# Routed experts: resident weights with a per-block copy, blocks of 256 rows, and a new row order

## The diff under test

A block has 256 rows in place of 512. The block counts become 85 (parts of 23, 23 and 39) in L0f and 53 (23, 15 and 15) in L1m. The parts of L0f change from 16, 32, 16 to 16, 16, 32 tiles, and 32 in place of 24 of its tiles are mixed late, in L1a. All experts' weights are loaded once into a tile WA; for each block VectorE reads the expert's offset into a register and copies its weights (624 or 642 elements a partition) from WA into WB, two blocks ahead. On a partition now lie two neighbouring rows of the sorted buffer, where before four rows 128 apart did. The gather ring has 2 buffers in place of 4, and the places of the tail and side steps between blocks are set anew.

```diff
+BLOCK = 256
-LATER, LATE_FIRST = 24, 32
+LATER, LATE_FIRST = 32, 40
...
-            PARTS = (16, 32, 16) if gated else (32, 16, 16)
+            PARTS = (16, 16, 32) if gated else (32, 16, 16)
...
+            RING, WR = 2, 4 if gated else 3
...
-            NB_ = [(top * n * P - NE) // BATCH + NE for n in PARTS]
+            NB_ = [(top * n * P - NE) // BLOCK + NE for n in PARTS]
...
-                at = max(at, first[p] + ((10, 4)[p - 1] if gated else 3))
+                at = max(at, first[p] + (5 if gated else 3))
...
-                    at += (2.5 if p == 1 else 2) if gated else 2
+                    at += 3.5 if gated else 3
...
-            side_after = dict(zip(free[0:14:2] + free[14:], range(NBATCH))) if gated else {}
+            side_after = dict(zip(free[::2], range(NBATCH))) if gated else {}
...
-            XB, WB, YB = mem.sb("XB", [P, 4, TB, D]), mem.sb("WB", [P, 4, WW]), mem.sb("YB", [P, 3, TB, D])
-            YG = mem.sb("YG", [P, 4, top, TB, D])
+            WA = mem.sb("WA", [P, NE * WW])
+            XB, WB, YB = mem.sb("XB", [P, 4, TK, D]), mem.sb("WB", [P, WR, WW]), mem.sb("YB", [P, 3, TK, D])
+            YG = mem.sb("YG", [P, RING, top, TB, D])
...
-                return dram[bass.ds(start, BATCH), :].rearrange("(t p) d -> p t d", p=P)
+                return dram[bass.ds(start, BLOCK), :].rearrange("(p t) d -> p t d", p=P)
...
+                    sp.dma_start(WA[:, :].rearrange("p (e w) -> p e w", e=NE), io[weights].rearrange("(e p) w -> p e w", p=P)).then_inc(S["w_in0"].sem, 16)
...
-                    def expert(J):
-                        p = part_of[J]
-                        which = sp.value_load(BT[0:1, p, 1, J - first[p]:J - first[p] + 1], min_val=0, max_val=(NE - 1) * P)
-                        made(sp, "expert" if gated else "expert_out", J - 3)
-                        sp.dma_start(WB[:, J % 4, :], io[weights][bass.ds(which, P), :]).then_inc(S[WEIGHTS_IN[J % 4]].sem, 16)
...
-                            made(g, "mix", b - 3)
+                            made(g, "mix", b - RING + 1)
...
-                        made(pe, WEIGHTS_IN[J % 4], 16 * (J // 4 + 1))
+                        made(pe, "w_in1", J + 1)
...
+                    def weights_of(J):
+                        if J < BLOCKS:
+                            p = part_of[J]
+                            if J == 0:
+                                made(dv, "w_in0", 16)
+                            if J == first[p] or J == 0:
+                                made(dv, "prep", p + 1)
+                            which = dv.value_load(BT[0:1, p, 1, J - first[p]:J - first[p] + 1], min_val=0, max_val=(NE - 1) * WW)
+                            made(dv, "expert", J - WR + 1)
+                            pace(nc.vector, S)
+                            nc.vector.tensor_copy(WB[:, J % WR, :], WA[:, bass.ds(which, WW)]).then_inc(S["w_in1"].sem, 1)
+
+                    for J in range(2):
+                        weights_of(J)
                     for J in range(BLOCKS):
                         if gated:
...
+                            weights_of(J + 2)
                             if J in side_after:
...
```

More of the change, by code:

```diff
@@ L956, in routed_experts @@
             MOST = max(PARTS) * P
-            SPAN = MOST + BATCH
-            ROWS = NE * SPAN + BATCH
+            SPAN = MOST + BLOCK
+            ROWS = NE * SPAN + BLOCK
             FILLED = 16 * (NE + 1)
             parts = range(len(PARTS))
+            RING, WR = 2, 4 if gated else 3
             part_tile = [sum(PARTS[:p]) for p in range(len(PARTS) + 1)]
-            NB_ = [(top * n * P - NE) // BATCH + NE for n in PARTS]
+            NB_ = [(top * n * P - NE) // BLOCK + NE for n in PARTS]
             first = [sum(NB_[:p]) for p in range(len(PARTS) + 1)]
-            BLOCKS, MAXB, THR = first[-1], max(NB_), MOST // BATCH
+            BLOCKS, MAXB, THR, TK = first[-1], max(NB_), MOST // BLOCK, BLOCK // P
             part_of = [p for p in parts for _ in range(NB_[p])]
@@ L973, in routed_experts @@
                         step_after[int(at)] = b
-                    at += (2.5 if p == 1 else 2) if gated else 2
+                    at += 3.5 if gated else 3
             free = [J for J in range(first[1] + 1, BLOCKS) if J not in step_after]
-            side_after = dict(zip(free[0:14:2] + free[14:], range(NBATCH))) if gated else {}
+            side_after = dict(zip(free[::2], range(NBATCH))) if gated else {}
             done_steps = len(step_after)
             sorted_x = [nc.dram_tensor(f"{L}_sorted_x{p}", (ROWS, D), F32).ap() for p in parts]
-            sorted_y = [nc.dram_tensor(f"{L}_sorted_y{p}", (NB_[p] * BATCH, D), F32).ap() for p in parts]
+            sorted_y = [nc.dram_tensor(f"{L}_sorted_y{p}", (NB_[p] * BLOCK, D), F32).ap() for p in parts]
             mem = Memory(nc, L)
@@ L1000, in routed_experts @@
             BT = mem.sb("BT", [P, len(PARTS), 3, MAXB], I32)
[L1001 to L1003 removed]
+            WA = mem.sb("WA", [P, NE * WW])
+            XB, WB, YB = mem.sb("XB", [P, 4, TK, D]), mem.sb("WB", [P, WR, WW]), mem.sb("YB", [P, 3, TK, D])
+            YG = mem.sb("YG", [P, RING, top, TB, D])
+            XT, SG, G = mem.sb("XT", [P, 2, BATCH]), mem.sb("SG", [P, 2, BLOCK]) if gated else None, mem.sb("G", [P, 2, 2, BLOCK])
             ACC, AC2 = mem.sb("ACC", [P, 3 if gated else 2, TB, D]), mem.sb("AC2", [P, 1 if gated else 3, TB, D])
@@ L1008, in routed_experts @@
             psC, psL = psR[:, 0:(GT + 1) * NE], psH[:, 0:2, :].rearrange("p u (t k) -> p u t k", t=TB)
-            ROWS_IN, WEIGHTS_IN, STORED = ("rows_in0", "rows_in1", "rows_in2", "rows_in3"), ("w_in0", "w_in1", "weights_rest", "weights_in"), ("stored0", "stored1", "stored2")
-            GATHERED = ("gathered0", "gathered1", "gathered2", "gathered3")
+            ROWS_IN, STORED = ("rows_in0", "rows_in1", "rows_in2", "rows_in3"), ("stored0", "stored1", "stored2")
+            GATHERED = ("gathered0", "gathered1", "gathered2", "gathered3")[:RING]
             wt8, base8, kthr = TAB[:, 0:8], TAB[:, 8:16], TAB[:, 16:16 + THR]
@@ L1046, in _ @@
                         sp.dma_start(RBI[:, :], io[bias].partition_broadcast(P)).then_inc(S["router_in"].sem, 16)
+                    sp.dma_start(WA[:, :].rearrange("p (e w) -> p e w", e=NE), io[weights].rearrange("(e p) w -> p e w", p=P)).then_inc(S["w_in0"].sem, 16)
                     made(sp, "zeroed", 1)
                     for p in parts:
-                        sp.dma_start(rows_at(sorted_x[p], NE * SPAN), AC2[:, 0]).then_inc(S[f"filled{p}"].sem, 16)
+                        sp.dma_start(rows_at(sorted_x[p], NE * SPAN), AC2[:, 0, 0:TK, :]).then_inc(S[f"filled{p}"].sem, 16)
                     def fill(p, e):
                         made(sp, "prep", p + 1)
-                        last = sp.value_load(BT[0:1, p, 2, e:e + 1], min_val=0, max_val=ROWS - BATCH)
-                        sp.dma_start(rows_at(sorted_x[p], last), AC2[:, 0]).then_inc(S[f"filled{p}"].sem, 16)
+                        last = sp.value_load(BT[0:1, p, 2, e:e + 1], min_val=0, max_val=ROWS - BLOCK)
+                        sp.dma_start(rows_at(sorted_x[p], last), AC2[:, 0, 0:TK, :]).then_inc(S[f"filled{p}"].sem, 16)
                     for e in range(NE):
@@ L1063, in rows @@
                             made(sp, f"scattered{p}", 16 * top * PARTS[p])
-                        start = sp.value_load(BT[0:1, p, 0, J - first[p]:J - first[p] + 1], min_val=0, max_val=ROWS - BATCH)
+                        start = sp.value_load(BT[0:1, p, 0, J - first[p]:J - first[p] + 1], min_val=0, max_val=ROWS - BLOCK)
                         made(sp, "turned2", J - 3)
                         sp.dma_start(XB[:, J % 4], rows_at(sorted_x[p], start)).then_inc(S[ROWS_IN[J % 4]].sem, 16)
-                    def expert(J):
-                        p = part_of[J]
-                        which = sp.value_load(BT[0:1, p, 1, J - first[p]:J - first[p] + 1], min_val=0, max_val=(NE - 1) * P)
-                        made(sp, "expert" if gated else "expert_out", J - 3)
-                        sp.dma_start(WB[:, J % 4, :], io[weights][bass.ds(which, P), :]).then_inc(S[WEIGHTS_IN[J % 4]].sem, 16)
                     def side_rows(b):
@@ L1091, in _ @@
                             rows(J + 3)
-                            expert(J + 3)
                         if J + 1 in side_after:
@@ L1124, in _ @@
                         for b in range(lo, hi):
-                            made(g, "mix", b - 3)
+                            made(g, "mix", b - RING + 1)
                             for t in range(b * TB, (b + 1) * TB):
                                 for k in range(top):
-                                    nc.gpsimd.indirect_dma_start(out=YG[:, b % 4, k, t % TB, :], out_offset=None, in_=sorted_y[p][:, :],
-                                                                 in_offset=bass.IndirectOffsetOnAxis(ap=IDY[:, k, t:t + 1], axis=0)).then_inc(S[GATHERED[b % 4]].sem, 16)
```

(61 more changed lines are left out.)

2 lines of the change are left out of this document (removed).

## The program it belongs to

```python
# L0: each token goes to its two best of 8 experts (H=128, F=176)
probs = softmax(x @ router_weight); topk_idx = top_k(probs, 2)
y1, y2 = split(x @ w1[e]);  o[e] = (silu(y1) * y2) @ w2[e]
x = layernorm(x + sum over the two experts of probs[e] * o[e])

# L1: each token goes to one expert, the best of the best group (D=128, F=256)
y[e] = relu(x @ w1[e] + b1[e]) @ w2[e] + b2[e]
z = layernorm(x + g_prob * e_prob * y[e], ln2_g, ln2_b)   # inside the feed-forward block
x = layernorm(x_before + z)
```

## The kernel as it stood

| | before |
|---|---|
| median of the runs | 4314.21 us |
| the profiled execution's own time | 4304.73 us |
| span of its profile | 4302.9 us |
| mean granted TensorE clock | 0.915 |
| busy: PE (matmul) / DVE (VectorE) / ACT (ScalarE) / POOL (GpSimd) | 3667.4 / 3221.0 / 2221.6 / 1733.9 us |
| DMA moved | 214.81 MB in 306791 packets, 285136 of them under 2 KB |
| L0f: first to last first-product of a block | 746.4 to 1132.5 us |
| L1m: first to last first-product of a block | 2377.2 to 2553.2 us |

### One profiled run, no edit

One profiled execution on the slowest core, in us unless ns is written; L12 is line 12 of the kernel. 1 busy time (PEld: TensorE's weight loads), 2 busy tenths in 40 slices (PEclk: granted clock), 3 DMA queues, 4 the chain that ended last, 5 costly groups with the idle time before them and its releaser, 6 DMA issues. The chain is left out here.

```text
span 4302.9 us, 135892 instructions
## 1 busy us (share of the span) xinstructions
PE 3667.4 (85%) x47928; PEld 2695.7 (63%) x47928; DVE 3221.0 (75%) x7754; ACT 2221.6 (52%) x4048; POOL 1733.9 (40%) x2905
## 2 busy tenths in 40 slices
PE   8996885588699998999996766999989687879986
PEld 6774664255477776677776554777764344457764
DVE  7996985035499887788995177999977677769975
ACT  4665661144344443667882344667863454535543
POOL 4667875613443111122454441332223244435544
PEclk9997995699899999999996887999999788989988
DMA  2011213377300000111001760001112000000001
GB/s 76 28 45 59 61 49 89 100 199 196 111 17 11 2 0 3 45 41 36 18 16 58 216 169 11 14 14 33 33 37 64 23 1 0 0 19 24 24 13 39
DMA packets 306791, 214.81 MB, mean 50 GB/s; under 512 B 51664, under 2 KB 285136, under 8 KB 306384
## 3 DMA queue, kind: packets, MB, share of 16 engines
q1 hardware_dynamic: 246704, 162.31, 13.2%
q0 software_dynamic: 12288, 25.19, 1.9%
q10 hardware_dynamic: 47520, 23.60, 1.9%
HBM read 127.08 MB, written 54.53 MB: 42 GB/s over the span
## 5 line engine op out<-in xcount | busy, mean ns | idle before, releaser
L1524 DVE TENSOR_TENSOR L0f_G<-L0f_SG,L0f_psH 128x512 f32<-128x512 f32 x106 | 73.0, 689 | 239.3 <-remote 116.8
L2464 POOL TENSOR_TENSOR L1a_rs<-L1a_ag,eps 128x1 f32<-128x1 f32 x64 | 12.9, 202 | 402.7 <-DVE L1a_ag L2629 402.7
L697 ACT ACTIVATE L2a_PT<-L2a_psP 128x512 f32<-128x512 f32 x256 | 138.8, 594 | 63.9 <-PE L2a_psP L618 63.5
L749 DVE TENSOR_REDUCE L1x_mx<-L1x_psS 128x16 f32<-128x1024 f32 x128 | 156.0, 1219 | 16.3 <-PE L1x_psS L572 15.6
L749 DVE TENSOR_REDUCE L2a_mx<-L2a_psS 128x16 f32<-128x1024 f32 x128 | 156.3, 1221 | 10.9 <-PE L2a_psS L572 8.9
L697 ACT ACTIVATE L1x_PT<-L1x_psP 128x512 f32<-128x512 f32 x256 | 138.9, 595 | 44.7 <-PE L1x_psP L618 44.3
L768 DVE TENSOR_TENSOR L1x_PR<-L1x_psS,L1x_mx 128x1024 f32<-128x1024 f32 x128 | 156.4, 1222 | 6.3
L768 DVE TENSOR_TENSOR L2a_PR<-L2a_psS,L2a_mx 128x1024 f32<-128x1024 f32 x128 | 156.1, 1220 | 4.2
L1105 POOL DMA_INDIRECT L0f_sorted_x<-X,L0f_IDX x128 | 123.3, 963 | 83.9 <-issue 35.7
L618 PE MATMUL L1x_psP<-W,L1x_PR 128*128 128x128 f32 x1024 | 135.1, 275 | 7.6 <-ACT L1x_OT L673 7.4
L633 PE MATMUL L1x_psB<-VB,L1x_PT 128*64 128x18 f32 x4096 | 141.0, 212 | 0.3 <-DVE L1x_ON L783 0.3
(11 more groups left out here) (622 smaller groups left out, 11845.9 us busy)
## 6 DMA issues: line engine op xcount, KB each, us to landing
L0f_WB<-in_w12a SPq DMA_DIRECT2D x53, 312.0 KB
L0f_XB<-L0f_sorted_x SPq DMA_DIRECT2D x53, 256.0 KB
L0f_sorted_y<-L0f_YB ACTq DMA_DIRECT2D x53, 256.0 KB
L1m_WB<-in_w12b SPq DMA_DIRECT2D x37, 321.0 KB
L1m_XB<-L1m_sorted_x SPq DMA_DIRECT2D x37, 256.0 KB
L1m_sorted_y<-L1m_YB ACTq DMA_DIRECT2D x37, 256.0 KB
L0x_VS<-in_ctx SPq DMA_DIRECT2D x64, 128.0 KB, 2.8
KB<-L1x_QK SPq DMA_DIRECT2D x256, 32.0 KB, 1.8
```

The lines of the kernel that those rows point to most:

```text
L697: nc.scalar.activation(PT[:, A.par, 4 * hb:4 * hb + 4, :], psP[:, hb], ACT.Copy).then_inc(S[done].sem, 1)
L749: nc.vector.tensor_reduce(heads4(mx[:, T.par, :].unsqueeze(2))[:, :, :, 0], psSH, AX, ALU.max).then_inc(S["maxed"].sem, 1)
L1524: nc.vector.tensor_tensor(G[0:f, J % 2, c, :], SG[0:f, c, :], up, ALU.mult).then_inc(S["g_ready"].sem, 1)
L2464: nc.gpsimd.tensor_tensor(rs[:, A.par, 0:1], ag[:, A.par, 1:2], eps[:, 0:1], ALU.add).then_inc(S["var_eps"].sem, 1)
```

## Measured

Change in run time: +1.2%.

The changed kernel took 4356.42 us (median of ten runs, 4344.37 to 4369.49), the kernel before 4301.12 us beside it (ten runs, 4276.55 to 4321.03). The ratio is 1.0125, with a 95% interval of 1.0097 to 1.0154: slower, where faster was forecast. The profiled executions have spans of 4360.9 and 4302.9 us, 58.0 us apart, with a mean granted TensorE clock of 0.900 after 0.915.

A forecast was written before the change was run, and what follows sets the result against it. VectorE's period, 2.7 us a block, was to bound L0f. Terms of -24 and -40 (L0f), +6 (L1a) and +10 (L1m) summed to -48 us, giving 4266 us, range 4195 to 4345 us.

The forecast's parts named there:

- The term for L1m: In L1m, 53 copies and loads of 1.4 us add 74 us to VectorE, TensorE saves about 50: a loss of 10 us.
- The single price: In L1m, one weight copy with its register load on VectorE was put at 1.4 us.
- The terms for L0f: In L0f, 85 blocks at VectorE's 2.7 us gain 24 us, and 40 of some 140 lost us come back.
- a further 40 us: In L0f, 40 of some 140 lost us return through half the work per block and fewer loads in flight.
- The term for L1a: In L1a, eight more late tiles cost perhaps 6 us.
- The strongest way to end slower: In L0f, VectorE's period leaves TensorE gaps, clock stays low, 85 blocks take 5 us each: 4345 us; slower had chance 0.24.
- Two prices: On VectorE in L0f, per block: a 624-column copy about 0.7 us, a register load 0.3 to 1.0 us.

## Afterwards

### Why the prediction was wrong

**The main cause.** The change made the kernel 55 us slower because in L1m, the second mixture of experts, VectorE copies a block's weights behind the bias add. That add waits for TensorE's second products, and TensorE's next first products need just those weights, so bias add, register load and copy stand between the one and the other. TensorE idles 1.25 us in a block of 3.46 us, and L1m, from its first block to the next stage, takes 295.3 us in place of 239.3. With the copy moved ahead of the bias add and nothing else changed, L1m took 240.7 us and the kernel 4296.19 us, level with the 4295.86 of the kernel before. TensorE also stops 4.6 to 5.1 us behind each tail step (VectorE's mixing and normalising of finished rows between two blocks), and the granted clock falls to 0.70 in that half. These stops stayed when the copy was moved, 3.9 to 5.2 us at a clock of 0.79, so they are not what the 55 us hung on.

**The term for L1m failed.** The forecast counted VectorE's extra work in L1m, 53 copies and register loads of 1.4 us, set it against TensorE's saving, and came to a loss of 10 us; it was 56. The term was a sum of busy times, but VectorE was never full: in the half where the tail steps run it was busy 20.35 us of 40. What was missing was the place of the copy in the order of the two engines. The diff showed it: the copy comes last in VectorE's turn, and "two blocks ahead" is no distance when TensorE itself runs a block ahead of the add. The single price was too high, even: a copy of 642 columns took 0.50 us and the gap for the register 0.41, 0.9 us in all against 1.4.

**The terms for L0f,** the first mixture. The period was forecast to be VectorE's, 2.7 us a block, for a gain of 24 us over 85 blocks. It was 2.41 us where nothing disturbs it, which is TensorE's: by that alone the gain is 254 - 205 = 49 us. But a further 40 us were to come back from the time that L0f's blocks lose beside the scatter of rows to their experts and the gathers that bring them back, and there the step failed. From the first block to the next stage, L1a, the changed kernel spent 372.4 us, 168 above 85 x 2.41; the kernel before spent 409.1, 155 above 53 x 4.80. The lost time did not shrink, it grew by 13 us, and the first block came 26 us later after L0f's first load, a term that the forecast had at nothing. All of L0f gave 10.5 us where 64 were forecast. The forecast took the lost time for a cost of bytes in flight and of work per block; the changed kernel moves 41.7 MB less, and beside the scatter a block of half the size still took about 13 us at a DMA share of 0.23.

**Why L0f's lost time stayed** is only partly settled. Windows of the kernel before, up to the end of its scatter at 859 us and behind it, and of the changed kernel behind the end of its scatter at 866 us (the 85 us ahead of that held 105 matrix products). The columns are the stretch, its length, busy time and instruction counts of TensorE's products and weight loads, VectorE, ScalarE and GpSimd, then clock, DMA share and GB/s:

```profile
746.40:859.20 112.80, 63.88 (x192) 33.48 (x192) 9.65 (x14) 17.36 (x28) 75.62 (x79) 0.69 0.32 98
859.20:1155.50 296.30, 236.07 (x1178) 157.92 (x1178) 124.66 (x422) 119.16 (x224) 92.63 (x104) 0.89 0.67 183
```

```profile
866.00:1153.00 287.00, 214.13 (x1252) 183.73 (x1251) 156.62 (x531) 123.24 (x346) 74.80 (x83) 0.87 0.42 118
```

At 26 products a block before and 16 after, the loss ahead of the scatter's end went from 77 to 69 us, and the loss behind it from 77 to 98. For the first part a run gives half an answer. With the last scatter held back until 20 blocks were stored, blocks ran at 2.4 us with TensorE busy 50 us of 50 at a clock of 1.00; so without the scatter beside them the first blocks lose nothing. Held back, it only moved the loss: GpSimd's gather for the first tail step then stood behind the scatter, VectorE waited 74.2 us for it, and the kernel took 4356.95 us, in one run. By which path a scatter slows the other engines is open, and it does not always: L1m's scatter, from 2381 to 2425 us, left the changed kernel's period there where it was, with 26 transpositions in 45 us (two a block, 3.46 us each). No run separates the larger part, behind the scatter, and its cause is open. Why L0f's first block came 26 us later is open as well; it came 20 to 26 us later in every run that had the changed L0f.

**The term for L1a** held: eight more late tiles were priced at 6 us, and L1a took 4.6 us longer from its first tile to its last, in one execution of each kernel.

**The strongest way to end slower** was put as gaps from VectorE's period in L0f, a low clock, 5 us a block, 4345 us. The time came near, 4356, and so did the picture of gaps and a low clock, but in the other mixture, and from the order of the work, not from its amount. That it came near is luck.

**Two prices.** VectorE's copy was estimated at 0.7 us; it took 0.48 us for 624 columns, at a mean of 488 ns. The Trainium skill, "VectorE: DVE Perf Modes", section "The perf-mode tier table", has fp32 copies within SBUF at twice the rate of one element a cycle, and its section "The TRN2 errata" a measured fixed term of about 150 cycles at 0.96 GHz: an estimate from that page is (624/2 + 150)/0.96 = 481 ns, and the trace agrees. The register load was priced at 0.3 to 1.0 us and took 0.30 us at the median on VectorE, 0.299 at the least. The Trainium skill, "DMA: Bandwidth & Descriptors", section "Latency and other measured facts", gives a floor of about 600 ns for a `tensor_load`; here the measurement decides.

### What to carry to other kernels

When a step moves into an engine's instruction order, write out for both engines what comes before it and what waits behind it, and count the slack from there; an offset of "two blocks ahead" in the program is none if the consumer also runs ahead. A prefetch belongs ahead of the wait for the result, so that the engine does it while it would be waiting; and a long step in the same queue, as the tail step here, still holds it up (5.18 us of TensorE's time in one case). And a busy sum prices only an engine that is full: where every engine is under two thirds and the DMA share is low, look for a ring of hand-overs, and expect little from fewer bytes.

### What the runs showed of the hardware that was not expected

- While GpSimd scattered L0f's rows, blocks of about 2.4 us took about 13 us, at a granted clock of 0.54 and a DMA share of 0.23; the same blocks with no scatter beside them kept TensorE busy all the time at 1.00. Where a scatter joined blocks already running, they took about 5 us, and the scatter in L1m had no such effect on a period of 3.46 us.
- 41.7 MB and 87 thousand packets less on the DMA went with no gain in the whole time: with L1m's copy moved, and so no ring, the kernel took 1.0004 of the time before (0.9976 to 1.0033).
- In L1m of the changed kernel, stops of 4.7 us behind tail steps went with a granted clock of 0.70 to 0.73, and four first products behind one took 2.04 us in place of 1.10. What such a wait cost was thus more than the wait.
